# Adjacency-biased attention over 4096 nodes: contiguous score reads, products grouped by chunk, and another order at both ends

## The diff under test

- The score product reads 512 contiguous columns of the keys' array and writes them into its bank in the order (quadrant, window, 32 columns). The host puts the adjacency's columns in the same order. Each bank of 512 is signalled by itself, and VectorE adds it by itself: 256 adds of 512 columns instead of 128 of 1024, each with its own maximum.
- Within a chunk, the eight HI products come first, waiting only for each HI piece, then the eight LO products.
- The product that moves the row sums comes after the first chunk of the tile's own products.
- VectorE's adds are moved within the tile, the normalisation's Newton steps on GpSimd move between two splits, and the first and last tiles have another order.
- The first tile's four adjacency chunks are loaded early, two of them into a buffer of their own.

```diff
 def score(i, slot, c):
-    need(pe, s_ready, SC * t + c - 1)
     for b in range(2):
+        need(pe, s_ready, SB * t + 2 * c + b - 3)
         for h in range(HALVES):
-            done = three_passes(s_bank[2 * (c % 2) + b],
+            done = three_passes(s_bank[2 * (c % 2) + b].rearrange("p (a w j) -> p w a j", a=QUADS, j=S),
                                 lambda part: z_tile[:, slot, part, h, :],
-                                lambda part: x1T_split[:, h, part, :].rearrange(
-                                    "p (c w a j) -> p c a w j", c=SC, w=WC, a=QUADS, j=S
-                                )[:, c, b * QUADS // 2:(b + 1) * QUADS // 2, :, :],
+                                lambda part: x1T_split[:, h, part, c * SCW + b * BANK:
+                                                       c * SCW + (b + 1) * BANK]
+                                .rearrange("p (w a j) -> p w a j", a=QUADS, j=S),
                                 h == 0, h == HALVES - 1)
-    done.then_inc(s_product, 1)
+        done.then_inc(s_product, 1)
 def attend(i, slot, c):
-    chunk_ready(pe, t, c)
-    for piece in range(PP * c, PP * (c + 1)):
+    pieces = range(PP * c, PP * (c + 1))
+    for piece in pieces:
+        need(pe, pT_hi, HC * t + piece + 1)
         for k in range(GT):
             pe.matmul(... HI ...)
+    for piece in pieces:
+        need(pe, pT_lo_dve if piece % PP else pT_lo_pool, SC * t + c + 1)
+        for k in range(GT):
             done = pe.matmul(... LO ...)
 def add_adj(i, slot, c):
-    dve.tensor_tensor_reduce(... 1024 columns of s_pair[c % 2] ...)
+    for b in range(2):
+        hold(dve, "vector", s_product, SB * t + 2 * c + b + 1)
+        dve.tensor_tensor_reduce(... 512 columns of s_bank[2 * (c % 2) + b] ...)
 def step(i, slot):          # TensorE
     attend(*behind, 3)
-    move_sums(t, slot)
     score(*ahead, 2)
     attend(i, slot, 0)
+    move_sums(t, slot)
 def step(i, slot):          # VectorE
+    add_adj(*ahead, 0)
     pT_lo(t - 1, 3)
-    add_adj(*ahead, 0)
     transpose_p(t, 0)
+    add_adj(*ahead, 1)
     pT_lo(t, 0)
-    add_adj(*ahead, 1)
     transpose_p(t, 1)
     residual(*behind)
     residual_stats(*behind)
     pT_lo(t, 1)
-    add_adj(*ahead, 2)
     transpose_p(t, 2)
+    add_adj(*ahead, 2)
     pT_lo(t, 2)
 def first_step():           # VectorE
     transpose_p(0, 0)
     pT_lo(0, 0)
+    transpose_p(0, 1)
     add_adj(0, 1, 2)
-    transpose_p(0, 1)
+    pT_lo(0, 1)
     add_adj(0, 1, 3)
     whole_max(1, 1)
-    pT_lo(0, 1)
 def last_steps(i):          # TensorE
+    attend(i, 0, 0)
     move_sums(2 * i, 0)
-    for c in range(SC):
+    for c in range(1, SC):
         attend(i, 0, c)
+    attend(i, 1, 0)
     move_sums(2 * i + 1, 1)
-    for c in range(SC):
+    for c in range(1, SC):
         attend(i, 1, c)
 # ScalarE, before the last tile: the splits of three chunks come between its exponentials
-step(TILES - 2, 0)
+exp(TILES - 2, 0, 0)
+...
+for c in range(2 * PP):
+    pT_hi_part(TILES - 2, c)
 exp(TILES - 1, 1, 0)
+for c in range(2 * PP, 3 * PP):
+    pT_hi_part(TILES - 2, c)
+exp(TILES - 1, 1, 1)
 # VectorE, last tile: chunks alternate between two transposed buffers
-    transpose_p(t, 0)
+    transpose_p(t, 0, pT_last[0], after=2)
+    pT_lo(t, 0, pT_last[0])
     transpose_p(t, 1, pT_last[1], after=2)
-    pT_lo(t, 0)
 # SyncE, before the attention
+for c in range(AR, SC):
+    sp.dma_start(adj_first[:, c - AR], adj[0][:, c * SCW:(c + 1) * SCW]).then_inc(adj_early[c - AR], 16)
 # GpSimd, per tile
+def turn(t, i, slot, again):
+    pT_lo(t, 0)
+    pT_lo(t, 1)
+    newton(TILES + 2 * i + slot, slot)
+    pT_lo(t, 2)
+    finish(i, slot, again)
+    pT_lo(t, 3)
```

More of the change, by code:

```diff
@@ L47 @@
 AR = 2
+SB = 2 * SC
 AW = SCW // QUADS
@@ L107, in two_layers @@
     dealt = at("dealt", [P, DR, QUADS, AW], F32, R_WORK + 32 * KB)
+    adj_first = at("adj_first", [P, DR, SCW], F32, R_WORK + 32 * KB)
     pT = at("pT", [P, CT, P], F32, R_WORK + 40 * KB)
-    pT_last = [pT, at("pT_last", [P, CT, P], F32, R_WORK + 44 * KB)]
+    pT_last = [at("pT_last", [P, CT, P], F32, R_WORK + 44 * KB), pT]
     adj_ring = at("adj_ring", [P, AR, SCW], F32, R_WORK + 44 * KB)
@@ L139, in two_layers @@
     rstd = little("rstd", [P, 1])
-    row_max_of = little("row_max_of", [P, SC])
+    row_max_of = little("row_max_of", [P, SB])
     chunk_max = little("chunk_max", [P, 1])
@@ L206, in two_layers @@
         adj_loaded = [sem(f"adj_loaded{i}") for i in range(AR)]
+        adj_early = [sem(f"adj_early{i}") for i in range(SC - AR)]
         p_dealt = [sem(f"p_dealt{i}") for i in range(SC)]
@@ L320, in store_z, with load_adj @@
                                  ).then_inc(z_stored[slot], 16)
+            def load_adj(t, c):
+                sp.dma_start(adj_ring[:, c % AR], adj[t][:, bass.ds(c * SCW, SCW)]
+                             ).then_inc(adj_loaded[c % AR], 16)
             load_group(0, 0, False)
             load_group(0, 1, False)
+            load_adj(0, 0)
+            load_adj(0, 1)
             with sp.Fori(0, GROUPS // 2 - 1) as i:
@@ L327, in _ @@
                     store_z(i, slot)
[L330 to L336, removed]
             for slot in range(2):
                 sp.wait_ge(z_stored[slot], 16 * GT)
-            for slot in range(2):
                 sp.dma_start(z_tile[:, slot].bitcast(F32), z_dram[slot]).then_inc(z_loaded[slot], 16)
-            sp.wait_ge(x_added, TILES)
             for slot in range(2):
                 sp.wait_ge(x1b_stored[slot], 16 * TILES // 2)
+            for c in range(AR, SC):
+                sp.dma_start(adj_first[:, c - AR], adj[0][:, c * SCW:(c + 1) * SCW]).then_inc(adj_early[c - AR], 16)
+            sp.wait_ge(x_added, TILES)
             for slot in range(2):
@@ L346, in _ @@
             store_z(GROUPS // 2 - 1, 0)
[L347 to L351, removed]
+            store_z(GROUPS // 2 - 1, 1)
             for c in range(AR):
-                sp.wait_ge(s_ready, SC + c - AR + 1)
+                sp.wait_ge(s_ready, 2 * (c + 1))
                 load_adj(1, c)
@@ L371, in feed @@
                 if ahead >= 2:
-                    sp.wait_ge(s_product, SC * (t + 1))
+                    sp.wait_ge(s_product, SB * (t + 1))
                     sp.dma_start(z_tile[:, slot].bitcast(F32), z_dram[t + 2]).then_inc(z_loaded[slot], 16)
@@ L378, in feed @@
                 if ahead >= 1:
-                    sp.wait_ge(s_ready, SC * (t + 1) + 1)
+                    sp.wait_ge(s_ready, SB * (t + 1) + 2)
                     load_adj(t + 1, 2)
@@ L383, in feed @@
                 if ahead >= 1:
-                    sp.wait_ge(s_ready, SC * (t + 1) + 2)
+                    sp.wait_ge(s_ready, SB * (t + 1) + 4)
                     load_adj(t + 1, 3)
@@ L390, in feed @@
                     for c in range(AR):
-                        sp.wait_ge(s_ready, SC * (t + 1) + c + 3)
+                        sp.wait_ge(s_ready, SB * (t + 1) + 2 * c + 6)
                         load_adj(t + 2, c)
@@ L400, in _ @@
             feed(TILES // 2 - 1, 1, True, 0)
+            sp.wait_ge(ln_done, 2 * TILES - 1)
+            sp.dma_start(out[TILES - 2], normed[:, 0, :]).then_inc(last_stored, 16)
             sp.wait_ge(ln_done, 2 * TILES)
             sp.dma_start(out[TILES - 1], normed[:, 1, :]).then_inc(last_stored, 16)
-            sp.wait_ge(last_stored, 16)
+            sp.wait_ge(last_stored, 32)
         @block.tensor
@@ L576, in attend @@
                     need(pe, o_read, t - 1)
-                chunk_ready(pe, t, c)
-                for piece in range(PP * c, PP * (c + 1)):
+                pieces = range(PP * c, PP * (c + 1))
+                for piece in pieces:
+                    need(pe, pT_hi, HC * t + piece + 1)
                     for k in range(GT):
-                        jt = piece * GT + k
-                        pe.matmul(o_bank[slot][:, :], pT_split[:, piece % 4, HI, k, :], rhs_split[:, jt, :, :],
-                                  start=(jt == 0), stop=False)
+                        pe.matmul(o_bank[slot][:, :], pT_split[:, piece % 4, HI, k, :],
+                                  rhs_split[:, piece * GT + k, :, :], start=(piece == 0 and k == 0), stop=False)
+                for piece in pieces:
+                    need(pe, pT_lo_dve if piece % PP else pT_lo_pool, SC * t + c + 1)
+                    for k in range(GT):
                         done = pe.matmul(o_bank[slot][:, D:2 * D], pT_split[:, piece % 4, LO, k, :],
-                                         rhs_split[:, jt, HI, :], start=False, stop=(jt == TILES - 1))
+                                         rhs_split[:, piece * GT + k, HI, :], start=False,
+                                         stop=(piece == HC - 1 and k == GT - 1))
                     done.then_inc(pv_done, 1)
@@ L775, in _ @@
                 step(2 * i + 1, 1)
-            step(TILES - 2, 0)
+            exp(TILES - 2, 0, 0)
+            for c in range(HC - PP, HC):
+                pT_hi_part(TILES - 3, c)
```

(108 more changed lines are left out.)

## The program it belongs to

```python
agg = adj @ x
x   = layernorm(x + relu(agg @ W.T + b))
q, k, v = x @ Wq.T + bq, x @ Wk.T + bk, x @ Wv.T + bv
a   = q @ k.T / 16 + adj + adj
x   = layernorm(x + softmax(a, axis=-1) @ v)
```

## Baseline

| what | before |
|---|---|
| time, median of 3 runs | 1207.63 us (1205.38 to 1209.3) |
| the profiled execution: its own time, its span | 1209.78 us, 1208.1 us |
| TensorE busy, share of the span | 1172.8 us, 97% |
| VectorE, ScalarE, GpSimd busy | 810.7, 496.5, 600.5 us |
| score matmuls of 512 columns | 1536 (3 lines x 512), mean 0.40 us |
| attention matmuls, 512 and 256 columns | 1024 and 1024, mean 0.396 and 0.282 us |
| VectorE's add of adjacency, 128x1024 | 128, mean 1.215 us |
| dealt, from issue to landing | 4.1 us (median) |

### One profiled run, no edit

The page is one execution under the profiler, slowest core; times in us unless marked ns, Lnnn a source line. Parts: engine busy times, 40 slices in busy tenths (PEclk is TensorE's granted clock), DMA queues, the critical chain, the costliest instruction groups (busy, mean ns, idle before and its releaser), DMA issues.

```text
span 1208.1 us, 22226 instructions
## 1 busy us (share of the span) xinstructions
PE 1172.8 (97%) x6266; PEld 999.5 (83%) x6266; DVE 810.7 (67%) x1384; ACT 496.5 (41%) x741; POOL 600.5 (50%) x1086
## 2 busy tenths in 40 slices
PE   7999999999999998999999999999999999999985
PEld 7888888888888876888888888888888888888864
DVE  6766556656655885767667767767767767767764
ACT  6533433433332762443443343343343343343341
POOL 0277777777778520343444444444444444443443
PEclk9999999999999999999999999999999999999997
DMA  8666676676664688799899899789898789888872
GB/s 263 217 218 222 231 226 216 222 234 213 223 231 150 174 236 213 199 215 208 189 210 213 192 216 206 200 219 205 201 214 217 194 213 211 200 211 210 205 168 50
DMA packets 153000, 249.33 MB, mean 206 GB/s; under 512 B 16560, under 2 KB 111536, under 8 KB 152976
## 3 DMA queue, kind: packets, MB, share of 16 engines
q1 hardware_dynamic: 148416, 236.58, 75.2%
q0 software_dynamic: 4560, 12.46, 3.2%
HBM read 160.89 MB, written 20.97 MB: 151 GB/s over the span
## 4 chain that ended last, share of the span: by engine, by line
PE 55%; DVE 1%; issue 1%; POOL 1%; DMA 0%; ACT 0%; SPq 0%; ACTq 0%; DVEq 0%; POOLq 0%
PE o_bank L581 18%; PE o_bank L583 9%; PE s_pair L410 9%; PE s_pair L412 9%; PE s_pair L411 9%; DVE pT_split L806 0%; DMA dealt<-scores 0%; POOL pT_split L1174 0%; PE t_bank L569 0%; ACT pT_split L753 0%; DVE pT L958 0%; DVE scores L936 0%; SPq L364 0%; POOL normed L1119 0%; DVE pT_last L958 0%
## 5 line engine op out<-in xcount | busy, mean ns | idle before, releaser
L581 PE MATMUL o_bank<-rhs_split,pT_split 128*128 128x512 f32 x1024 | 366.4, 396 | 10.7 <-DVE pT_split L806 6.4
L1174 POOL TENSOR_TENSOR pT_split<-pT,pT_split 128x512 fp32r<-128x512 f32 x126 | 163.2, 1295 | 375.9 <-ACT pT_split L753 375.1
L473 PE MATMUL o_bank<-rhs_split,a_split 128*128 128x512 f32 x1024 | 321.7, 395 | 0.0
L583 PE MATMUL o_bank<-rhs_split,pT_split 128*128 128x256 f32 x1024 | 288.4, 282 | 0.0
L753 ACT ACTIVATE pT_split<-pT 128x512 fp32r<-128x512 f32 x252 | 145.4, 624 | 328.0 <-DVE pT L958 323.7
L581 PEld LDWEIGHTS o_bank<-rhs_split,pT_split 128*128 128x128 f32 x1024 | 193.5, 189 | 58.8 <-POOL pT_split L1174 12.7
L476 PEld LDWEIGHTS o_bank<-rhs_split,a_split 128*128 128x128 f32 x1024 | 192.4, 188 | 45.5
L679 ACT ACTIVATE a_split<-a_raw 128x1024 fp32r<-128x1024 f32 x128 | 135.5, 1061 | 207.8 <-DMA a_raw<-in_adjT 161.9
L806 DVE TENSOR_TENSOR pT_split<-pT,pT_split 128x512 fp32r<-128x512 f32 x126 | 128.8, 1022 | 118.9 <-ACT pT_split L753 118.9
L410 PE MATMUL s_pair<-x1T_split,z_tile 128*128 128x512 f32 x512 | 206.8, 404 | 1.7 <-DVE row_max_of L936 1.0
L958 DVE STREAM_TRANSPOSE pT<-dealt 128x1024 f32<-128x1024 f32 x126 | 156.5, 1242 | 74.3 <-DMA dealt<-scores 69.4
(11 more groups left out here) (111 smaller groups left out, 1081.2 us busy)
## 6 DMA issues: line engine op xcount, KB each, us to landing
a_raw<-in_adjT SPq DMA_DIRECT2D x128, 512.0 KB, 6.0
adj_ring<-in_adj SPq DMA_DIRECT2D x128, 512.0 KB, 5.3
dealt<-scores SPq DMA_DIRECT2D x512, 128.0 KB, 4.1
z_scratch<-z_stage SPq DMA_DIRECT2D x32, 256.0 KB, 3.2
z_tile<-z_scratch SPq DMA_DIRECT2D x32, 256.0 KB, 4.1
x_raw<-in_xT SPq DMA_DIRECT2D x8, 512.0 KB, 4.3
resid<-in_x SPq DMA_DIRECT2D x32, 128.0 KB, 2.3
x_scratch<-normed POOLq DMA_DIRECT2D x32, 128.0 KB, 2.3
```

What stands on the lines that cost most here:

```text
L473: pe.matmul(o_bank[slot][:, :], a_split[:, slot, c, HI, cols], rhs_split[:, jt, :, :], start=(jt == 0), stop=False)
L581: pe.matmul(o_bank[slot][:, :], pT_split[:, piece % 4, HI, k, :], rhs_split[:, jt, :, :], start=(jt == 0), stop=False)
L583: done = pe.matmul(o_bank[slot][:, D:2 * D], pT_split[:, piece % 4, LO, k, :], rhs_split[:, jt, HI, :], start=False, stop=(jt == TILES - 1))
L1174: pool.tensor_tensor(pT_split[:, PP * c % 4, LO], turned[:, 0:GT], pT_split[:, PP * c % 4, HI].bitcast(F32), ALU.subtract).then_inc(pT_lo_ ...
```

## Timing with the edit

Change in run time: -0.82%.

The kernel after takes 1197.67 us (median of 6 runs, 1194.63 to 1202.68), the kernel before 1208.15 us in the same comparison (median of 6, 1205.38 to 1209.85). The ratio is 0.9918, with a 95% interval of 0.9891 to 0.9946: 10.5 us faster, half of the 21 us that were forecast.

The account below looks back on a forecast made before the run. The prediction took TensorE to bound the attention and summed 1207.6 - 12 (score matmuls) - 4 (start) - 5 (end) = 1187 us, range 1177 to 1200 us, with chances 0.87 faster, 0.06 within 0.3%, 0.07 slower.

Parts of the forecast that it names:

- TensorE has work in flight all the time, so the steady part can gain only from shorter matmul intervals: Attention, 600 to 800 us: TensorE is the bound; reordering gains only where it idles, 5.2, 5.8 and 13.3 us.
- Contiguous reads gain 0.008 us for each of 1,536 score matmuls, 12 us: Score product: intervals fall from 0.237 us to the projection's 0.229 us, if the scattered PSUM write costs nothing; 12 us.
- Grouping the products should be neutral: Attention products of a chunk: HI before LO changes no time, since the first layer's HI, HI, LO, LO pair takes the same.
- The scattered write is the largest doubt: Score product's PSUM write, shown by no row: at the read's cost about 1199 us, at twice its penalty possibly 1220 us.
- The longer adds hide behind TensorE; the finer release helps a little: VectorE's doubled adds: about 0.9 us more a tile, hidden by some 30% free time; finer bank release helps a little.
- About 4 us at the start and 5 at the end: Attention's two ends: earlier adjacency and transposes ahead of adds recover about 4 of 5.2 us; the end 5 of 19.

## Review

### Why the prediction was wrong

**The main cause of the measured outcome.** The kernel became 10.5 us faster mainly where the attention starts, not because its matmuls are shorter: of 14.1 us between two profiled executions, 8.6 us lie ahead of the third tile's first score, 4.0 us in the following 29 tiles, 1.5 us behind the last tile's first score. Those 29 tiles should have given about 11. VectorE's new order took most of that back: the add of chunk 2 was put behind a transpose that waits for dealt data, and TensorE waits for that add. With the add put ahead of the transpose again, the kernel took 1189.6 us, ratio to before 0.9861 (0.9845 to 0.9878) instead of 0.9918 (0.9891 to 0.9946), and this wait was gone.

**"TensorE has work in flight all the time, so the steady part can gain only from shorter matmul intervals": this step failed.** It priced the steady part by TensorE alone and put the new order of VectorE's adds there at nothing. The tile fell to 22.26 us where nothing waited, but the 29 tiles lost 8.6 us to waits, 5.8 of them to the one moved add.

That TensorE never idled was true of the kernel before and didn't carry over: the chain that follows the scores (exponential, deal, transpose, split, and VectorE's adds between them) had no room below it. From one tile's first exponential to the next's it took 22.82 us on average, 22.73 us over the last 18 tiles, against TensorE's 22.65 us. With the contiguous read alone TensorE needs 22.56 us a tile, but the chain took 22.71 us, and no time was gained. In the kernel after, with TensorE's tile at 22.26 us, the chain took 22.58 us, and with the add ahead 22.42 us. When only half of the adjacency was moved, it took 22.23 us, TensorE waited for nothing between the tiles and the time was 1180.8 us. So in the kernel after, the load of the transfers holds the chain up. By which way is open: with half the adjacency, VectorE's subtractions also never fell together with GpSimd's, and took 0.69 us on average between 600 and 1100 us instead of 1.15 us.

**"Contiguous reads gain 0.008 us for each of 1,536 score matmuls, 12 us": right size, wrong owner.** The interval did fall, from 0.237 to between 0.227 and 0.229 us, and the tile by 0.39 us, which is 12.5 us over 32 tiles. But the contiguous read alone lowers the tile by 0.09 us (22.65 to 22.56), and that kernel took as long as before, ratio 0.9999 (0.9987 to 1.0011).

**"Grouping the products should be neutral": wrong for the tile, both ways.** Alone it makes the tile 0.11 us longer (22.76), without a change in the time (ratio 0.9992); on top of the contiguous read it takes off 0.30 us (22.56 to 22.26). What that is worth in time isn't clear of noise: with the add ahead, the kernel took 1192.4 us without grouping and 1189.6 us with it, in separate comparisons, and the intervals of their ratios to before overlap. In the two profiled executions grouping gains 8.1 us up to the last tile's first score and loses 5.3 us behind it.

**"The scattered write is the largest doubt": it costs nothing that shows.** Matmuls with it reach 0.227 us, those of the projection without it 0.229 us.

**"The longer adds hide behind TensorE; the finer release helps a little": the length does hide, the place doesn't.** Two adds of 512 columns take 2 x 0.675 us instead of 1.215 us and read the maximum once more, 0.08 us; for four chunks that makes the 0.9 us a tile that were estimated. With adds of 1024 columns in the new order, the kernel took 1197.6 us, the same as with the split adds. What was overlooked is what stands ahead of an add in VectorE's queue; the diff showed the exchange of two lines.

**"About 4 us at the start and 5 at the end": 9 against 10.1 us, right in sum by luck.** The start gave 8.6 us. Its two waits before, for VectorE's split:

```profile
475.81 0.47 PE L581 MATMUL o_bank<-rhs_split,pT_split 128*128 128x512 f32 x1 [1.29 <-DVE pT_split L806]
...
482.86 0.64 PE L581 MATMUL o_bank<-rhs_split,pT_split 128*128 128x512 f32 x1 [3.92 <-DVE pT_split L806]
```

Both went, and with them a stretch of lower clock behind the longer one (granted clock 0.80 on average between 480 and 485 us before, a mix of the levels 2.4 and 1.2 GHz; 1.00, 2.4 GHz throughout, after). The third tile's first score, at 487.3 us before and 478.7 us after, stays early when the kernel after gets its adds of 1024 columns back (479.3), and when its products alternate between HI and LO as before, with the add ahead (479.6); with the contiguous read alone it is at 487.3 us, with the grouping alone at 486.2 us. So the gain comes from the rest of the change there. Whether the early adjacency or the transposes ahead of the adds did it wasn't tried by itself. The end gave 1.5 us only, and the chain's lateness fits that: the last tile's first exponential starts 7.2 us after that tile's last score begins, 6.0 us before the change. With the add ahead and the products alternating, where TensorE doesn't run away from the chain, it starts after 2.1 us, and the end is 7.1 us shorter than before (62.6 to 55.5 us).

### What to carry to other kernels

Here an engine that was always busy was a bound only down to the pace of the chain behind it: measure that pace, for instance from one tile's exponential to the next's, before pricing a faster matmul in full. When two lines of an in-order engine change places, ask what the line that is now in front waits for and who waits for the line behind it. And try the parts of a matmul change apart and together: here neither part gained time alone.

### What was unexpected of the hardware

- The interval of a 512-column matmul depends on its neighbours: with contiguous reads, a chunk of scores behind eight products of 512 and then eight of 256 columns has two intervals of about 0.235 us and then 0.227 to 0.233 us; behind products that alternate between 512 and 256 columns the first four are at 0.233 to 0.241 us. With reads in runs of 32 columns it stays at 0.236 us either way. The reason is open.
- A subtraction on VectorE with both inputs in SBUF takes about twice as long when most of it falls into GpSimd's own: 0.69 us without overlap, 1.37 us with 0.82 us of overlap. Timeline of the kernel after, one alone, and one that starts during GpSimd's:

```profile
1039.53 0.68 DVE L822 TENSOR_TENSOR pT_split<-pT,pT_split 128x512 fp32r<-128x512 f32 x1
...
1043.56 1.30 POOL L1215 TENSOR_TENSOR pT_split<-pT,pT_split 128x512 fp32r<-128x512 f32 x1
1043.89 1.52 DVE L822 TENSOR_TENSOR pT_split<-pT,pT_split 128x512 fp32r<-128x512 f32 x1
```

The mean of this subtraction between 600 and 1100 us rose from 1.027 to 1.154 us, and the two now overlap in 60 of 88 cases, before in 44. The Trainium skill, page "GPSIMD Engine Reference", section "1. Specifications", lists GpSimd's SBUF interfaces as shared with VectorE, with contention for VectorE's instructions with two SBUF inputs; the trace agrees. Whether this slowed the chain wasn't tried: with the add put ahead of the transpose again the mean is 1.22 us, although the chain is faster.
